# Another order of rows in the loads of a graph layer on eight cores

**Profile.** How to read it: one execution, slowest core, us unless ns; L and a number is a source line. 1 busy time by engine, 2 the same in 40 slices (tenths; PEclk the granted TensorE clock), 3 DMA queues, 4 the chain that set the end, 5 groups by cost and what they waited for, 6 DMA issues and landing times.

```text
span 62.6 us, 955 instructions; the slowest of 8 cores (61.9 to 62.6 us)
## 1 busy us (share of the span) xinstructions
PE 57.6 (92%) x297; PEld 45.6 (73%) x297; DVE 46.0 (73%) x122; ACT 39.2 (63%) x96; POOL 7.1 (11%) x17
## 2 busy tenths in 40 slices
PE   5999998998999999999999999999999999999600
PEld 1334465665878888888888788899999999999400
DVE  0000997977989999958949999999889965477830
ACT  5400333333397986647669889999759769948730
POOL 1010555222200430000002300000000000000000
PEclk9999999999999999999999999999999999999999
DMA  0898999999999999999999999899830000000022
GB/s 0 259 253 177 265 322 328 289 258 305 302 354 356 354 344 324 279 297 350 322 337 339 289 344 242 296 193 237 295 136 0 10 0 0 0 0 0 0 84 84
DMA packets 6628, 13.49 MB, mean 216 GB/s; under 512 B 736, under 2 KB 2528, under 8 KB 6624
## 3 DMA queue, kind: packets, MB, share of 16 engines
q1 hardware_dynamic: 6624, 13.44, 71.0%
HBM read 13.18 MB, written 0.26 MB: 215 GB/s over the span
## 4 chain that ended last, share of the span: by engine, by line
PE 67%; DMA 17%; SPq 5%; DVE 3%; ACT 2%; issue 1%
PE ps_ax L514 49%; DMA raw<-in_full 17%; PE ps_half L514 9%; SPq L187 5%; PE ps_half L552 2%; PE ps_m L564 1%; PE ps_z L546 1%; PE ps_z L545 1%; PE ps_z L547 1%; PE ps_ax L573 1%; ACT hi L240 1%; PE ps_half L573 1%; DVE rstd L397 1%; ACT y_out L274 1%; ACT std L331 0%
## 5 line engine op out<-in xcount | busy, mean ns | idle before, releaser
L240 ACT ACTIVATE hi<-raw 128x512 fp32r<-128x512 f32 (+2 forms) x39 | 19.6, 513 | 10.4 <-DMA raw<-in_full 10.4
L356 DVE TENSOR_TENSOR lo<-raw,hi 128x512 fp32r<-128x512 f32 (+1 forms) x39 | 23.8, 620 | 0.5
L514 PE MATMUL ps_ax<-hi 128*128 128x512 f32 (+1 forms) x62 | 19.5, 374 | 0.4 <-ACT hi L240 0.3
L514 PE MATMUL ps_ax<-hi,lo 128*128 128x512 f32 (+1 forms) x62 | 18.8, 363 | 0.0
L514 PE MATMUL ps_ax<-lo,hi 128*128 128x512 f32 (+1 forms) x62 | 18.7, 362 | 0.0
L514 PEld LDWEIGHTS ps_ax<-hi 128*128 128x128 f32 x62 | 11.2, 189 | 4.6 <-DVE hi L343 3.1
L349 DVE TENSOR_TENSOR lo<-raw,hi 128x256 fp32r<-128x256 f32 x31 | 12.9, 417 | 1.9 <-ACT hi L238 1.6
L238 ACT ACTIVATE hi<-raw 128x256 fp32r<-128x256 f32 x24 | 10.0, 416 | 5.9 <-DMA raw<-in_full 5.7
L514 PEld LDWEIGHTS ps_ax<-hi,lo 128*128 128x128 f32 x62 | 11.7, 189 | 1.9
L514 PEld LDWEIGHTS ps_ax<-lo,hi 128*128 128x128 f32 x62 | 11.6, 189 | 2.0 <-DVE lo L356 0.2
L343 DVE CAST hi<-raw 128x256 fp32r<-128x256 f32 x7 | 2.2, 307 | 6.8 <-DMA raw<-in_full 6.7
(11 more groups left out here) (70 smaller groups left out, 50.0 us busy)
## 6 DMA issues: line engine op xcount, KB each, us to landing
raw<-in_full SPq DMA_DIRECT2D x24, 384.0 KB, 11.0
raw<-in_first SPq DMA_DIRECT2D x8, 256.0 KB, 8.2
raw<-in_second SPq DMA_DIRECT2D x8, 128.0 KB, 4.6
par<-in_params SPq DMA_DIRECT2D x2, 192.0 KB, 5.0
out<-y_out SPq DMA_DIRECT2D x2, 128.0 KB, 1.9
par<-in_params SPq DMA_DIRECT2D x1, 128.0 KB, 4.6
par<-in_params SPq DMA_DIRECT2D x1, 68.0 KB, 11.6
```

Source lines behind the costliest of these rows:

```text
L240: nc.scalar.activation(hi[:, s, cols], raw[:, r, cols], ACT.Copy).then_inc(hi_ready, 1)
L356: nc.vector.tensor_tensor(lo[:, s, cols], raw[:, r, cols], hi[:, s, cols].bitcast(F32), ALU.subtract).then_inc(lo_ready, 1)
L514: return nc.tensor.matmul(dst, x_part[:, s, x], adj_part[:, s, cols], start=start, stop=stop, skip_group_check=reopened)
```

**Old kernel.**

| what | before |
|---|---|
| median of 2 runs | 64.66 us (64.53 to 64.8) |
| the profiled execution | 64.36 us |
| its span, slowest core | 62.6 us (cores 61.9 to 62.6) |
| TensorE busy | 57.6 us (92%) |
| VectorE, ScalarE, GpSimd busy | 46.0, 39.2, 7.1 us |
| DMA | 13.49 MB, mean 216 GB/s |
| granted clock of TensorE | 0.993 to 1.000 |

**Reference program.**

```python
def _cxin_conv(x, a, eps, W, b):
    ax = a @ x                        # (4096, 4096) @ (4096, 128)
    h = ax + (1.0 + eps[0]) * ax
    for i in range(3):
        h = jax.nn.relu(h @ W[i].T + b[i])
    return h

out1 = _cxin_conv(x,  adj, eps1, W1, b1)
out2 = _cxin_conv(x2, adj, eps2, W2, b2)
merged = jnp.concatenate((out1, out2), axis=1) @ Wm.T + bm
return _layernorm(x + merged, axis=-1)
```

**Change tried.** In the loads of tiles 4 to 23, the source is seen as four groups of 32 rows and read across them, so that partition 4a+k takes row 32k+a of the tile. The partitions and the bytes of a load stay what they were. The first four tiles and the last eight are loaded as before.

```diff
                 source = full[i] if i < FULL else first[i - FULL] if i < TILES else second[i - TILES]
-                sp.dma_start(raw[:, i % RAW, block_cols(i)], source).then_inc(raw_landed[i % RAW], 16)
+                target = raw[:, i % RAW, block_cols(i)]
+                if CT <= i < FULL:
+
+                    source = source.rearrange("(k a) c -> a k c", k=4)
+                sp.dma_start(target, source).then_inc(raw_landed[i % RAW], 16)
```

**Outcome.** Slower: a run takes 5.0% more time than it did.

| what | before | after |
|---|---|---|
| median | 64.54 us (10 runs, 64.28 to 64.8) | 67.8 us (11 runs, 67.26 to 69.65) |
| ratio to before | | 1.0497, 95% interval 1.0464 to 1.053 |
| spans of the cores in the profiled execution | 61.9 to 62.6 us | 64.2 to 65.8 us |

The change makes the kernel 3.3 us, or 5%, slower. The work is the same: 955 instructions, 13.49 MB, 6,628 packets in both pages.

A forecast was written before the change was run, and what follows sets the result against it. Loads were taken to bound the kernel until 15.4 us, then TensorE at 1.38 us a tile. From 64.66 us, with nothing off or on the path and a small issue allowance, it forecast 64.7 us, range 63.9 to 66.4.

The forecast's parts named there:

- Removes no byte and no packet: Loads of the changed tiles: rows stay 3 KB, the transfer 384 KB, the partitions filled the same; only places in HBM move.
- The slack of 0.2 us a tile: Second stage, after 15.4 us: a load takes an estimated 1.18 us a tile, TensorE 1.38 us, so some 0.2 us spare.
- The issue hides behind the transfers: Issue of a load: the extra source dimension may lengthen it, but the backlog of transfers, 10.85 us issue to landing, hides it.
- twice 0.78 us: Issue of a load: 0.78 us in the longest row; even double that was claimed to stay hidden.
- nothing off the path, nothing on it: Whole kernel: the change neither removes nor adds time on the path, so 64.66 us becomes 64.7 with a small issue allowance.
- The sum: Whole kernel: 64.66 us, no time removed or added, 64.7 us with a small allowance for issue.
- a rival: First stage: rows 96 KB apart read 20% slower, tiles land 1.9 us later, about 67 us; slower by over 2%: 0.21.
- the first stage: Until 15.4 us: TensorE waits for each tile, and the saturated load stream, 234 to 320 GB/s, sets the kernel's pace.
- 1.6 us a tile: First stage, tiles 4 to 9: the time a tile used in the slower-read case, making them land 1.9 us later.

**Why the prediction was wrong.**

**The main cause.** The kernel became 5% slower (67.8 us against 64.54) because tiles 4 to 23 land later, and they do so because the four rows that go to neighbouring partitions lie 96 KB apart, 32 rows of 3 KB. A tile has landed when the last of its 16 landings is in, one from each DMA engine; tile 23, the last that is read in the new order, landed at 38.66 us in place of 35.11. With 4 KB of padding behind each group of 32 rows, and the same order of rows and form of transfer, the kernel took 65.91 us and without it 69.32 us, side by side on a chip where the kernel before took 65.41 us. That 4 KB also moves the tiles apart was not what helped: with 16 KB behind each tile alone, which puts the tiles at the same distance as the 4 KB did, the lowest run was 68.49 us, against 64.94 us for the lowest of the kernel before on that chip.

**"Removes no byte and no packet": right, and beside the point.** Both pages have 13.49 MB in 6,628 packets. Equal bytes said nothing about the rate or about the last engine to finish.

**The slack of 0.2 us a tile: nearly right before, gone after.** The prediction reckoned that once TensorE is the slower one, from 15.4 us on, each tile comes 0.2 us faster than it is used. TensorE takes 1.38 us a tile (24.91 us for 18 tiles). At 324 GB/s, the mean of the cores from 12 to 30 us before, a tile of 393 kB takes 1.21 us; at 292 GB/s, the mean after, 1.35 us. By the landings of tiles 9 to 23 it was 1.27 us a tile before and 1.39 us after. The loads no longer gained on TensorE, so time lost early was not made up, and tiles that came late were waited for: the idle time ahead of a tile's first product grew from 0.4 to 3.3 us on the slowest core (over all cores 0.4 to 1.7 us before and 1.8 to 4.4 us after).

**The issue hides behind the transfers: right for the form, but its length was underrated.** A load with the third dimension takes SyncE 535 ns instead of 328. With the third dimension alone, and rows in their old order, the kernel took 64.82 us, a ratio of 1.0 (0.9957 to 1.0043). In the changed kernel itself the issues took 655 to 1053 ns in the median, by core, and up to 2.11 us on the slowest, more than the twice 0.78 us that the prediction allowed for. With 4 KB of padding the median was 535 ns again, so the long issues come with the slow layout and not with the form alone. Whether they cost time of their own was not measured. Tile 9 speaks against it: it was issued 1.3 us later than before (medians over the cores), yet its first landing came 1.5 us earlier and only its last came 2.0 us later. The Trainium skill (DMA: Bandwidth & Descriptors, "Why a DMA increments its semaphore by 16 and not by 1") says that a transfer on the hardware queues uses the largest number of engines up to 16 that divides the slowest dimension of both sides. For 32 and 128 that is 16, and the trace agrees: 16 landings for each changed tile.

**The failed step: "nothing off the path, nothing on it".** The sum gave the order of the reads a cost of zero, and the forecast followed it: 64.7 us, at most 66.4, with 0.70 on no difference. The order of the reads cost 3.3 us. The prediction did name a rival, with a chance of 0.21 only: the stream is saturated in the first stage (until 15.4 us), so if the reads are 20% slower, tile 9 lands 1.9 us later and the time is about 67 us. That came near the result: tile 9 landed 2.0 us later (19.27 against 17.27 us) and the kernel took 67.8 us. But the near match is in part luck, for the path there was another one. Over the first stage, from 4 to 15.4 us, the cores received 269 to 282 GB/s against 274 to 288 before, 2% less by their means and not 20%. When tile 9 was complete, 4.84 MB had come in, against 4.36 MB before (medians over the cores): what came late were the last of its 16 landings, not the bytes as a whole. The price was off as well: the prediction took 1.6 us a tile, while tiles 4 to 9 landed 1.25 us apart before the change (9.76 to 17.27 us for six), and 20% of that for six tiles is 1.5 us. The lower rate came from 12 us on: to 30 us it was 275 to 302 GB/s by core in place of 318 to 332, some 10% and not 20%, which took the slack away.

**How the loss looks inside a load.** The 16 landings of tile 5 spread over 5.1 us instead of 3.4 us, and those of tiles 6 to 23 over 3.4 to 6.7 us instead of 1.8 to 3.2 us (medians over the cores), while the busy share of the engines stays near 1.0. Some engines are held up, and each tile waits for the last of them. With 4 KB of padding the spread of tiles 5 to 23 was 3.1 to 3.7 us. The packets of 3 KB took 164.8 ns on the mean over all cores in place of 156.7, by the packet records of the traces.

**What distance hurts.** 96 KB and 128 KB lose 5 to 6% and 100 KB loses 0.6 to 1.3%. So it isn't that the rows are far apart. The Trainium skill (DMA: Bandwidth & Descriptors, "Latency and other measured facts") reports loss of bandwidth at row pitches of large powers of two, from 512 KiB up, and that 4 KiB of padding brought the full rate back; it calls the aliasing of HBM channels an inference. This case agrees on the padding (320 to 326 GB/s with it, and 3.91 us of loss became 0.50), and shows such a loss at 96 KB, which is no power of two, and at 128 KB.

**What stays open.** Which rows collide, if that is what happens, was not seen: the traces hold no addresses. A layout in which every row of a tile lies 96 KB behind the row before it, with a two-dimensional source and tiles 3 KB apart, cost 1.5% only (65.61 us), though all distances inside a load are multiples of 96 KB. So a distance of 96 KB is not enough by itself. That it hurts together with neighbouring rows being read at the same time is one reading, that it needs the three-dimensional source another; neither was tried alone. That both distances that hurt are multiples of 32 KB is an observation on two values and not a rule. What makes up the rest of 0.6 to 1.5%, which the kernels at 100 KB and with every row 96 KB apart keep, was not isolated either.

**What to carry to other kernels.**

Where a profile shows the DMA engines at a busy share near 1.0 and the consumer with as little slack as here (a tile loaded in 1.21 us for one used in 1.38 us), the order in which a load walks through HBM is on the critical path, and a change of it that keeps every byte and packet deserves a term in the sum. Look at the last of a load's landings beside the rate: from 4 to 12 us the rate did not fall here, and tile 5 still landed 1.6 us later. Keep the rows of a load one behind the other, or, where they must be gathered at a fixed distance, try that distance with 4 KB of padding before giving the layout up. To tell form from place, keep the form of the transfer and give the rows their old order: one run did that here.

**What the runs showed of the hardware that was not expected.**

- Busy DMA engines are no sign of rate: from 12 to 30 us, at a share of 1.00, the slowest core's stream was 318 GB/s before and 275 GB/s after.
- Rate is no sign of when a load is complete: from 4 to 12 us the cores received 271 to 292 GB/s after and 255 to 281 before, and tile 5 still landed at 14.61 us in place of 13.01, as its 16 landings spread over 5.1 us in place of 3.4 (medians over the cores).
- 4 KB of padding behind each 96 KB moved the kernel from 69.32 to 65.91 us; with 32 KB, on another chip, it took 69.56 us.
- Rows that are all 96 KB apart kept 318 to 324 GB/s, more than the 275 to 302 GB/s of four groups of neighbours 96 KB apart.
- A load whose source has a third dimension takes SyncE 535 ns to issue, against 328 ns with two. Where the groups lie 96 KB apart, the same issue took 655 to 1053 ns in the median, by core.
